# A 3x3 convolution after group normalization: rows combined by fours instead of pairs, and the residual added by an accumulating DMA within SBUF

## The chip, the cores and the metric

One core of a Trainium2 chip. The metric is the device time of one execution in microseconds, median of three runs.

## The reference

```python
x: (16, 128, 112, 112) float32; weight: (128, 128, 3, 3); bias: (128,)
def conv(x, weight, bias):
    xs = keep the 2 largest magnitudes of every 4 neighbouring channels of x, zero the others
    ws = the same for the input channels of weight
    return conv_general_dilated(xs, ws, strides (1, 1), padding ((1, 1), (1, 1))) + bias
def gn(v):            # 32 groups of 4 channels
    return (v - mean over group and pixels) / sqrt(var over group and pixels + 1e-5)
out = x + conv(gn(x), weight, bias)
```

## The kernel before

The 128 channels are the 128 partitions. An image is cut into 7 chunks of 16 rows (1792 pixels), and everything runs chunk by chunk: 112 slots, counted by t, written for each engine as a function `slot` and run by `slots` (L218), 98 of them in a loop over pairs of images and 14 unrolled. `xs` holds two whole images in float32; `x16[:, 0]` and `x16[:, 1]` hold the high and the low fp16 part of the sparse, normalized image.

The engines work at different distances ahead of the convolution of chunk t.

- **SyncE.** `move_mask` (L263) waits for the mask of chunk t+4, sends it to DRAM, issues the four DMAs of `load_block` (L258) that bring x of chunk t+5 once more, in another layout, into `xb` (partition = block of four channels and a quarter of the chunk, so that the four channels of a block lie side by side), and brings the mask back from DRAM as `mask_c`, one channel per partition. There is one `xb`, one `mask_b`, one `mask_c`.
- **ScalarE.** `absolute` (L374, L385) takes |x - mean| in place in `xb` for t+4; `high` (L387, L393) writes the high fp16 part for t+3; `add_up` (L421, L429) sums x and its square for the statistics; `keep_m1` and `keep_both` (L399, L405) copy parts of PSUM to `m16`; `evacuate` (L411, L418) moves two halves of chunk t from PSUM to `stage`, with scale and bias.
- **VectorE.** `compare` and `threshold` (L560, L574) find the second largest of four for t+4 and write the mask (L583); `sparse` (L586, L592) makes `z` = (x - mean) * mask for t+3; `low` (L595, L598) writes the low fp16 part; `combine` (L601) writes four row differences or sums to `v16` for t+2 (L607 to L610); `residual` (L612, L615) adds `stage` to `xs` for t. `keep_means`, `keep_var`, `keep_scale` and `finish_tuples` carry the statistics of the next image, in three slots of an image.
- **TensorE.** An fp32-like product is made of fp16 ones: high weight with high data for all nine taps (`main`), and corrections (low weight with high data, high weight with low data). The corrections are shared between the two rows of a pair, as in a fast FIR filter, by the pieces in `v16`. A chunk has two `QUADS`, each with two PSUM banks (even and odd rows): `first_step`, `second_step` and `last_step` (L779 to L791) issue 44 matmuls of 448 columns each, 88 a chunk. Two injections per quad (L798, L800) add `m16` back.
- **GpSimd.** Its `slot` (L358) waits until the residual of chunk t is added, issues the store of `xs` to `out`, waits until that has landed, and issues the load of the chunk two images later into the same place. These are DMAs of the software queue (q0 in the trace); SyncE's are in the hardware queue (q1).

The order on an engine is that of the code; nothing is reordered. Around the change it is, in GpSimd:

```python
pool.wait_ge(stage_free, t + 2)
pool.dma_start(out_chan[b, :, pix(s)], xs[:, p, pix(s)]).then_inc(stored[p][s], 16)
if exists(t + 2 * CHUNKS):
    pool.wait_ge(stored[p][s], 16 * (i + 1))
    pool.dma_start(xs[:, p, pix(s)], x_chan[b + 2, :, pix(s)]).then_inc(x_loaded[p][s], 16)
```

## Time and profile before

| | us |
|---|---|
| median of three runs | 2027.51 (2025.94 to 2027.9) |
| span of the profiled execution | 2017.2 |
| TensorE busy, 9979 matmuls | 1894.1 (94%) |
| VectorE busy | 1833.6 (91%) |
| ScalarE busy | 1207.9 (60%) |
| GpSimd busy | 136.2 (7%) |
| hardware DMA queue q1, share of 16 engines | 31.8% |
| software DMA queue q0, share of 16 engines | 27.4% |

The profiled execution's own device time is not recorded beside its span; the median lies 10.3 us above the span. Busy shares are averages over the whole span, in which the first 80 us prepare the weights and the first statistics, and the last 14 slots have no further x to load. A matmul's record is about 352 ns long but overlaps its neighbours, so its cost is read from busy time over count.

### The profile page before, as it was taken

Reading aid. Unit: us, or ns where it says so; the run is one execution under the profiler, and the core shown is the slowest. Engines: PE = TensorE matmul, PEld = TensorE weight load, DVE = VectorE, ACT = ScalarE, POOL = GpSimd, SP = SyncE. Lnnn points to the kernel's source line nnn. Section 1 sums busy time; section 2 is a strip of 40 time slices with the busy share of each in tenths; the row PEclk is TensorE's granted clock in tenths of the full one; section 3 lists DMA queues with packets and bytes.
Section 4 is the critical chain, followed back from the end, with each engine's and each line's share of the span. In section 5 each row is a group of like instructions: output and inputs, shape, how many; then the busy total and the mean of one; then the engine's idle time right before and its main releaser. Section 6 shows DMA issues by size and latency. Waiting matters only on the chain.

```text
span 2017.2 us, 27523 instructions
## 1 busy us (share of the span) xinstructions
PE 1894.1 (94%) x9979; PEld 971.5 (48%) x9979; DVE 1833.6 (91%) x1772; ACT 1207.9 (60%) x1348; POOL 136.2 (7%) x247
## 2 busy tenths in 40 slices
PE   0599999999999999999999999999999999999998
PEld 0244544555445545444545454445544555455554
DVE  7999998999999999999999999899999999999992
ACT  4656666666666656656666665666656666664442
POOL 4000000000000000000000000000000000000000
PEclk9799999999999999999999999999999999999999
DMA  8466666666566666666665665656666566654431
GB/s 255 144 182 186 190 192 177 190 192 187 183 186 184 190 182 187 185 181 192 191 191 182 187 191 180 191 178 192 180 185 193 185 192 185 188 177 129 139 114 73
DMA packets 173030, 362.39 MB, mean 180 GB/s; under 512 B 72032, under 2 KB 144096, under 8 KB 172896
## 3 DMA queue, kind: packets, MB, share of 16 engines
q1 hardware_dynamic: 140640, 155.00, 31.8%
q0 software_dynamic: 32256, 205.54, 27.4%
q8 instruction: 92, 1.51, 0.3%
q14 instruction: 42, 0.34, 0.1%
HBM read 232.03 MB, written 128.45 MB: 179 GB/s over the span
## 4 chain that ended last, share of the span: by engine, by line
DVE 38%; DMA 21%; issue 17%; SPq 11%; ACT 8%; PE 4%; DVEq 0%; POOL 0%; POOLq 0%; ACTq 0%
DMA xb<-x 21%; DVE mask_b L583 11%; SPq L261 10%; ACT xb L385 8%; DVE tmp L567 6%; DVE tmp L568 5%; DVE tmp L578 3%; PE banks L744 3%; DVE tmp L572 3%; DVE x L598 2%; SPq L266 1%; DVE tmp L570 1%; DVE v L608 1%; DVE v L609 1%; DVE v L610 1%
## 5 line engine op out<-in xcount | busy, mean ns | idle before, releaser
L744 PE MATMUL banks<-x,w_hi 128*128 128x444 f16 (+3 forms) x4032 | 835.1, 352 | 0.0
L744 PE MATMUL banks<-v,w_sum 128*128 128x444 f16 (+1 forms) x2688 | 583.3, 353 | 21.7 <-DVE v L610 19.3
L744 PEld LDWEIGHTS banks<-x,w_hi 128*128 128x128 f16 x4032 | 395.7, 98 | 368.2 <-issue 3.7
L385 ACT ACTIVATE xb<-xb,params 128x1792 f32<-128x1792 f32 x110 | 196.8, 1789 | 510.7 <-DMA xb<-x 505.3
L744 PEld LDWEIGHTS banks<-v,w_sum 128*128 128x128 f16 x2688 | 263.0, 99 | 264.3 <-issue 25.4
L429 ACT ACTIVATE junk<-xs,shift 128x1792 f16<-128x1792 f32 x214 | 379.7, 1774 | 7.2 <-DMA xs<-x 6.6
L744 PE MATMUL banks<-v,w_lo 128*128 128x444 f16 (+1 forms) x1344 | 328.5, 353 | 44.5 <-ACT m L408 43.1
L393 ACT ACTIVATE x<-z,params 128x1792 f16<-128x1792 f32 x112 | 200.4, 1790 | 215.8 <-DVE z L592 215.8
L744 PE MATMUL banks<-v,w_hi 128*128 128x444 f16 (+1 forms) x1344 | 328.3, 353 | 0.0
L418 ACT ACTIVATE stage<-banks,bias_s,w_pow 128x896 f32<-128x896 f32 x224 | 241.8, 1080 | 34.6 <-PE banks L800 27.5
L615 DVE TENSOR_TENSOR xs<-xs,stage 128x1792 f32<-128x1792 f32 x112 | 226.1, 2019 | 23.4 <-ACT stage L418 23.4
L598 DVE SCALAR_TENSOR_TENSOR x<-z,params,x 128x1792 f16<-128x1792 f32 x112 | 232.7, 2078 | 1.9 <-ACT x L393 1.9
L592 DVE SCALAR_TENSOR_TENSOR z<-xs,params,mask_c 128x1792 f32<-128x1792 f32 x112 | 232.9, 2079 | 0.3 <-DMA mask_c<-mask_dram 0.3
L583 DVE TENSOR_TENSOR mask_b<-xb,tmp 128x1792 uint8<-128x1792 f32 x110 | 223.9, 2036 | 3.8
L567 DVE TENSOR_TENSOR tmp<-xb 128x896 f32<-128x896 f32 x110 | 120.0, 1091 | 109.6 <-ACT xb L385 109.4
L744 PEld LDWEIGHTS banks<-v,w_lo 128*128 128x128 f16 x1344 | 124.4, 98 | 187.1 <-ACT m L408 81.4
L744 PEld LDWEIGHTS banks<-v,w_hi 128*128 128x128 f16 x1344 | 131.6, 98 | 123.0
L361 POOL DMA_DIRECT2D out<-xs x112 | 60.2, 537 | 1431.0 <-DVE xs L615 1419.4
L607 DVE TENSOR_TENSOR v<-x 128x1792 f16<-128x1792 f16 x112 | 122.3, 1092 | 22.1 <-PE banks L800 10.3
L402 ACT ACTIVATE m<-banks 128x448 f16<-128x448 f32 x224 | 120.1, 536 | 13.9 <-PE banks L744 13.6
L610 DVE TENSOR_TENSOR v<-x 128x1792 f16<-128x1792 f16 x112 | 121.5, 1085 | 0.0
L608 DVE TENSOR_TENSOR v<-x 128x1792 f16<-128x1792 f16 x112 | 121.5, 1085 | 0.0
(84 smaller groups left out, 1027.5 us busy)
## 6 DMA issues: line engine op xcount, KB each, us to landing
xs<-x POOLq DMA_DIRECT2D x112, 896.0 KB, 4.8
out<-xs POOLq DMA_DIRECT2D x112, 896.0 KB, 3.8
xb<-x SPq DMA_DIRECT2D x440, 224.0 KB, 4.0
mask_dram<-mask_b SPq DMA_DIRECT2D x112, 224.0 KB, 2.1
mask_c<-mask_dram SPq DMA_DIRECT2D x112, 224.0 KB, 4.2
stage<-x SPq DMA_DIRECT2D x4, 224.0 KB, 7.3
xs<-x SPq DMA_DIRECT2D x4, 224.0 KB, 7.8
v<-weight SPq DMA_DIRECT2D x1, 576.0 KB, 3.6
```

The lines of the kernel that those rows point to most:

```text
L261: sp.dma_start(dst[GROUPS * q:GROUPS * (q + 1), :, :], x_block[b, :, :, px]).then_inc(done, 16)
L385: nc.scalar.activation(blk, blk, ACT.Abs, bias=params[:, p, 1:2], scale=1.0).then_inc(abs_done, 1)
L393: nc.scalar.activation(rows(0, k), z[:, :], ACT.Copy, scale=params[:, p, 2:3]).then_inc(hi_done, 1)
L418: nc.scalar.activation(dst, src, ACT.Identity, bias=bias_s[:, 0:1], scale=w_pow[:, 3:4]).then_inc(set_free, 1)
L429: nc.scalar.activation(junk[:, :], xs[:, p, pix(k)], ACT.Square if square else ACT.Identity, bias=shift[:, 0:1], scale=1.0, accum_out=sums ...
L567: V.tensor_tensor(tmp[:, 0:2, :], blk[:, 0:2, :], blk[:, 2:4, :], ALU.min).then_inc(pair_min, 1)
L583: V.tensor_tensor(mask_b[:, :, :], blk, tmp[:, 1:2, :].to_broadcast([P, BLOCK, QPIX]), ALU.is_ge).then_inc(mask_done, 1)
L592: V.scalar_tensor_tensor(out=z[:, :], in0=xs[:, p, pix(k)], scalar=params[:, p, 0:1], in1=mask_c[:, :], op0=ALU.subtract, op1=ALU.mult).th ...
L598: V.scalar_tensor_tensor(out=rows(1, k), in0=z[:, :], scalar=params[:, p, 2:3], in1=rows(0, k), op0=ALU.mult, op1=ALU.subtract).then_inc(l ...
L608: V.tensor_tensor(v16[:, ring, 1], d1, d2, ALU.add)
L615: V.tensor_tensor(xs[:, p, pix(k)], xs[:, p, pix(k)], stage[:, :, :].rearrange("p h w -> p (h w)"), ALU.add).then_inc(stage_free, 1)
L744: return nc.tensor.matmul(dst[:, :, u:v], w, src[:, :, u + dx:v + dx], start=start, stop=stop, skip_group_check=True)
```

## The change

The convolution now works on fours of rows. Row j of every four of a chunk has a PSUM bank of its own (`banks[:, unit, y]`, two units of four banks, a unit per chunk). `x16` is read directly by row (`xrow`). Shared corrections go through `s16`, the high and low part of sums of row pairs, which VectorE (`pair_sums`, `sum_low`) and ScalarE (`sum_high`) make; three differences (`ef`, `f1`, `g3`) replace `v16`; a fourth, `d16`, is the difference of two pre-products that ScalarE copies out (`keep_pre`). The shared product is copied from banks 1 and 2 to banks 0 and 3 (`seed`). 14 combined filters stand in `w_all`, made from 39 transposes. The sparse product and the high part move from three chunks ahead to two.

`stage` has two buffers. VectorE adds no residual: GpSimd issues a DMA from `stage` to `xs`, both in SBUF, that adds, and the store waits for it. The load of the chunk before is issued between the two. There are two mask areas in DRAM, and `load_block` is issued behind a wait for `z_done`.

The core of the diff:

```diff
             def move_mask(c, odd, following):
                 sp.wait_ge(mask_done, c + 1)
-                sp.dma_start(mask_out, mask_b[...]).then_inc(mask_out_done, 16)
+                sp.dma_start(mask_out[odd], mask_b[...]).then_inc(mask_out_done, 16)
+                if not isinstance(c, int) or c > 0:
+                    sp.wait_ge(z_done, c)
                 if following is not None:
                     load_block(*following, xb[:, :, :], xb_loaded)
                 sp.wait_ge(mask_out_done, 16 * (c + 1))
...
             def slot(i, b, p, s, t):                                  # GpSimd
-                pool.wait_ge(stage_free, t + 2)
+                pool.wait_ge(half_free, 2 * (t + 1) + 2)
+                pool.sem_inc(staged, 1)
+                pool.dma_start(xs[:, p, pix(s)], stage[:, unit_of(p, s), :, :].rearrange("p h w -> p (h w)"),
+                               accum_op=ALU.add).then_inc(added, 16)
+                more = exists(t + 2 * CHUNKS)
+                if (p, s) != (0, 0) and more:
+                    load_next(i, b - int(s == 0), p - int(s == 0), (s - 1) % CHUNKS)
+                pool.wait_ge(added, 16 * (t + 1))
+                pool.sem_inc(stage_free, 1)
                 pool.dma_start(out_chan[b, :, pix(s)], xs[:, p, pix(s)]).then_inc(stored[p][s], 16)
-                if exists(t + 2 * CHUNKS):
-                    pool.wait_ge(stored[p][s], 16 * (i + 1))
-                    pool.dma_start(xs[:, p, pix(s)], x_chan[b + 2, :, pix(s)]).then_inc(x_loaded[p][s], 16)
+                if (p, s) == (1, CHUNKS - 1) and more:
+                    load_next(i, b, p, s)
...
             def slot(i, b, p, s, t):                                  # ScalarE, new
+                seed(t, p, s, 0)
+                seed(t, p, s, 1)
+                if exists(t + 11):
+                    add_up(fi, fp, fk, False, before)
+                    add_up(fi, fp, fk, True, before + 1)
+                if s == 4 and exists(t + CHUNKS):
+                    square_root(b + 1)
+                if exists(t + 2):
+                    high(t + 2, *ahead(i, p, s, 2))
+                    sum_high(t + 2, *ahead(i, p, s, 2))
+                if exists(t + 1):
+                    ni, nq, nk = ahead(i, p, s, 1)
+                    keep_pre(t + 1, nq, nk)
                 if exists(t + 4):
                     absolute(t + 4, *ahead(i, p, s, 4))
                 evacuate(t, p, s, 0)
                 evacuate(t, p, s, 1)
...
             def slot(i, b, p, s, t):                                  # VectorE, new
+                compare(t + 3)
+                keep_means (s == 3), keep_var (s == 4)
+                threshold(t + 3)
+                sparse(t + 2, ...)
+                pair_sums(t + 2)
+                dve.wait_ge(corr_done, t + 1)
+                near_diffs(t + 1, nk)
+                low(t + 2, ...)
+                sum_low(t + 2, ...)
+                far_diffs(t + 1, nk, ...)
+                finish_tuples (s == 2)
+                pre_diff(t + 1)
+                keep_scale (s == 4), channel_stats and keep_shift (s == 2)
-                residual(t, s, p)
...
             def slot(i, b, p, s, t):                                  # TensorE, new
+                pe.wait_ge(pre_kept, t + 1)
+                shared_product(p, s, 0)                               # 9 matmuls each
+                shared_product(p, s, 1)
+                pe.wait_ge(seeded, 2 * t + 1)
+                pe.wait_ge(diffs_done, t + 1)
+                diff_product(p, s, 1, WNC, LNC, e_diff)               # 6 each
+                diff_product(p, s, 0, W0, L0, f1)
+                pe.wait_ge(seeded, 2 * t + 2)
+                diff_product(p, s, 2, WB, LB, f3_diff)
+                diff_product(p, s, 3, W2, L2, g3)
+                pe.wait_ge(d_done, t + 1)
+                add_pre(p, s, 0, 0)                                   # 1 each
+                add_pre(p, s, 3, 1).then_inc(corr_done, 1)
+                pe.wait_ge(half_free, 2 * t + 2)
+                pre_products(nq, nk)                                  # 12
+                main(p, s, 0, W0, -1, WB, 1)                          # 6 each
+                main(p, s, 1, WC, 0, W2, 2).then_inc(half_done, 1)
+                main(p, s, 2, W0, 1, WB, 3)
+                main(p, s, 3, WC, 2, W2, 4).then_inc(half_done, 1)
```

Where the instructions come to stand. SyncE's queue in one slot, before:

```order
L266 DMA mask_dram<-mask_b 128x1792 [waits mask_done]
L261 ISA
L261 DMA xb<-x 32x4x448
L261 ISA
L261 DMA xb<-x 32x4x448
```

and with the change:

```order
L271 DMA mask_dram<-mask_b 128x1792 [waits mask_done]
L267 ISA [waits z_done]
L267 DMA xb<-x 32x4x448
L267 ISA
L267 DMA xb<-x 32x4x448
```

The first of the four loads of `xb` stands behind a wait for the sparse product. VectorE's queue from the comparison on, before:

```order
L567 TENSOR_TENSOR tmp<-xb 128x896 [waits abs_done]
L568 TENSOR_TENSOR tmp<-xb 128x896
L570 TENSOR_TENSOR tmp<-tmp 128x448 [waits pair_min]
L572 TENSOR_TENSOR tmp<-tmp 128x448 [waits pair_max]
L588 ISA
L592 SCALAR_TENSOR_TENSOR z<-xs,params,mask_c 128x1792 [waits mask_moved]
L578 TENSOR_TENSOR tmp<-tmp 128x448 [waits min_of_max,max_of_min]
L583 TENSOR_TENSOR mask_b<-xb,tmp 128x1792 [waits thr_done]
```

and with the change:

```order
L588 TENSOR_TENSOR tmp<-xb 128x896 [waits sum_lo_done,mask_done,abs_done]
L589 TENSOR_TENSOR tmp<-xb 128x896
L591 TENSOR_TENSOR tmp<-tmp 128x448 [waits pair_min]
L593 TENSOR_TENSOR tmp<-tmp 128x448 [waits pair_max]
L598 TENSOR_TENSOR tmp<-tmp 128x448 [waits min_of_max,max_of_min]
L601 REGISTER_ALU [waits thr_done]
L602 TENSOR_TENSOR mask_b<-xb,tmp 128x1792 [waits mask_out_done]
L610 SCALAR_TENSOR_TENSOR z<-xs,params,mask_c 128x1792 [waits sum_done,lo_done,mask_moved]
```

The sparse product went from before the mask comparison to behind it. ScalarE's queue around the absolute value, before:

```order
L385 ACTIVATE xb<-xb,params 128x1792 [waits xb_loaded]
L424 ISA
L425 REGISTER_ALU [waits x_loaded15]
L428 ISA [waits shift_kept]
L429 ACTIVATE junk,sums<-xs,shift 128x1792 [waits summed]
L415 REGISTER_ALU [waits quad_done]
L418 ACTIVATE stage<-banks,bias_s,w_pow 128x2x4x112 [waits stage_free]
```

and with the change:

```order
L423 ACTIVATE kept<-banks 128x896 [waits pre_done]
L401 REGISTER_ALU
L404 ACTIVATE xb<-xb,params 128x1792 [waits xb_loaded]
L437 ACTIVATE stage<-banks,bias_s,w_pow 128x2x4x112 [waits stage_free,half_done]
L437 ACTIVATE stage<-banks,bias_s,w_pow 128x2x4x112 [waits half_done]
L427 ISA
L428 ACTIVATE banks<-banks 128x448 [waits shared_done]
```

Both evacuations now stand directly behind the absolute value of `xb`; before, a sum of x stood ahead of the first half's, and four operations between the two.

## Rows read from the trace of the kernel before

**Rows 1.** Page, the chain that ended last, shares of the span by line.

```profile
DMA xb<-x 21%; DVE mask_b L583 11%; SPq L261 10%; ACT xb L385 8%; DVE tmp L567 6%; DVE tmp L568 5%; DVE tmp L578 3%; PE banks L744 3%; DVE tmp L572 3%; DVE x L598 2%; SPq L266 1%; DVE tmp L570 1%; DVE v L608 1%; DVE v L609 1%; DVE v L610 1%
```

**Rows 2.** Chain of waits from 1014 us: start us, length us, what.

```profile
1016.78 2.04 DVE mask_b L583
...
1018.83 0.33 SPq L266
...
1019.34 0.59 SPq L261
...
1021.63 4.27 DMA xb<-x
...
1025.93 1.80 ACT xb L385
...
1027.75 1.09 DVE tmp L567
```

**Rows 3.** Timeline: start us, length us, engine, line, operation, out and in, idle before.

```profile
1010.61 0.54 POOL L361 DMA_DIRECT2D out<-xs  x1 [12.89 <-DVE xs L615]
...
1011.05 1.09 DVE L567 TENSOR_TENSOR tmp<-xb 128x896 f32<-128x896 f32 x1 [1.23 <-ACT xb L385]
...
1014.13 2.08 DVE L592 SCALAR_TENSOR_TENSOR z<-xs,params,mask_c 128x1792 f32<-128x1792 f32 x1
...
1015.17 0.53 POOL L365 DMA_DIRECT2D xs<-x  x1 [4.03 <-DMA out<-xs]
```

**Rows 4.** Groups: line, engine, operation, shapes, count, busy us, mean ns, idle before, releasers.

```profile
L418 ACT ACTIVATE stage<-banks,bias_s,w_pow 128x896 f32<-128x896 f32 x224 | 241.8, 1080 | 34.6 <-PE banks L800 27.5 <-DVE xs L615 7.1
...
L598 DVE SCALAR_TENSOR_TENSOR x<-z,params,x 128x1792 f16<-128x1792 f32 x112 | 232.7, 2078 | 1.9 <-ACT x L393 1.9
L615 DVE TENSOR_TENSOR xs<-xs,stage 128x1792 f32<-128x1792 f32 x112 | 226.1, 2019 | 23.4 <-ACT stage L418 23.4
...
L385 ACT ACTIVATE xb<-xb,params 128x1792 f32<-128x1792 f32 x110 | 196.8, 1789 | 510.7 <-DMA xb<-x 505.3 <-DVE params L537 5.4
...
L607 DVE TENSOR_TENSOR v<-x 128x1792 f16<-128x1792 f16 x112 | 122.3, 1092 | 22.1 <-PE banks L800 10.3 <-DVE tuples L527 2.8
...
L567 DVE TENSOR_TENSOR tmp<-xb 128x896 f32<-128x896 f32 x110 | 120.0, 1091 | 109.6 <-ACT xb L385 109.4
...
L541 DVE SCALAR_TENSOR_TENSOR small<-small,cstat 128x1 f32<-128x1 f32 x16 | 3.5, 220 | 0.6
```

**Rows 5.** The mask comparison in 108:1790 and 1790:1960: ns min, median, max; first and last start.

```profile
L583 DVE TENSOR_TENSOR mask_b<-xb,tmp x97: 2024/2025/2026, 114.8 to 1776.8; 128x1792 uint8<-128x1792 f32 x97
...
L583 DVE TENSOR_TENSOR mask_b<-xb,tmp x10: 2024/2025/2027, 1793.5 to 1945.7; 128x1792 uint8<-128x1792 f32 x10
```

**Rows 6.** Stretches: busy us (instructions) by engine, granted clock, DMA share, GB/s.

```profile
108.00:1790.00 1682.00, 1637.42 (x8635) 837.92 (x8633) 1563.87 (x1489) 1055.08 (x1182) 104.00 (x195) 1.00 0.62 187
1790.00:1960.00 170.00, 169.83 (x901) 87.97 (x900) 159.30 (x144) 80.66 (x90) 5.86 (x11) 1.00 0.47 138
60.00:80.00 20.00, 7.71 (x30) 3.53 (x31) 19.45 (x17) 14.68 (x15) 2.11 (x4) 0.58 0.59 214
```

**Rows 7.** Stretches of one microsecond, same columns.

```profile
1011.00:1012.00 1.00, 1.00 (x7) 0.54 (x6) 0.95 (x1) 1.00 (x2) 0.14 (x1) 1.00 0.33 136
```

**Rows 8.** DMA queues in 1011:1015, 1016:1020, 1019.3:1026.3, 21:24: packets, MB, share of engines.

```profile
q0 software_dynamic: 144, 0.92, 56.1%
...
q0 software_dynamic: 144, 0.92, 68.7%
...
q1 hardware_dynamic: 1248, 1.38, 82.3%
q0 software_dynamic: 7, 0.00, 0.1%
...
q1 hardware_dynamic: 164, 0.27, 57.1%
q0 software_dynamic: 62, 0.36, 50.8%
```

More of the change, by code:

```diff
@@ L698, in slot @@
                 if s == 2 and more:
-                    keep_means(b + 1, 1 - p, bank_set(p, s, -1))
-                if s == 3 and more:
+                    finish_tuples(b + 1, sums_before(b + 2, 0))
+                if exists(t + 1):
+                    pre_diff(t + 1)
+                if s == 4 and more:
                     keep_scale(b + 1, 1 - p)
-                if exists(t + 3):
-                    sparse(t + 3, *ahead(i, p, s, 3))
-                if exists(t + 4):
-                    threshold(t + 4)
@@ L706, in slot @@
-                if exists(t + 3):
-                    low(t + 3, *ahead(i, p, s, 3))
-                if s == 1 and more:
-                    finish_tuples(b + 1, sums_before(b + 2, 0))
-                if s == 2 and more:
-                    keep_var(b + 1, bank_set(p, s, 0))
-                if exists(t + 2):
-                    dve.wait_ge(quad_done, QUADS * (t + 1))
-                    combine(t + 2, *ahead(i, p, s, 2), t + 4 if exists(t + 3) else t + 3)
-                if s == 1 and more:
+                if s == 2 and more:
```

468 lines of the change are left out of this document (249 added, 219 removed).

## The prediction

> **What bounds the kernel now.** The page's list of busy engines would name TensorE, but the chain that ended last names something else: the load of the blocked copy of x, the mask comparison, SyncE's issue of that load and ScalarE's absolute value [rows 1]. I therefore read the chain in order of time. Per chunk it runs: the mask comparison ends, SyncE issues the mask's DMA and then four DMAs of xb, the last lands, ScalarE takes the absolute value in place, VectorE compares, and the next comparison ends [rows 2]. It is a ring, because there is one xb: chunk t+5 may not be loaded before chunk t+4's comparison has read it. One turn, from compare start to compare start, is 1027.75 - 1011.05 = 16.7 us [rows 2, 3]. By groups, ScalarE waited 505.3 us for xb and VectorE's first comparison 109.4 us for ScalarE [rows 4]: both have slack, and the ring has none.
>
> The mask comparison comes every (1776.8 - 114.8) / 96 = 17.31 us over the 97 that have loads of x beside them, and every (1945.7 - 1793.5) / 9 = 16.91 us in the last ten [rows 5]. The excess of 17.31 over a plain 16.7 is the statistics' operations, which stand inside the ring in three slots of an image. TensorE costs 169.83 / 901 = 0.1885 us per matmul where it never idles [rows 6], 16.6 us for the 88 of a chunk, so it is nearly as late as the ring: an edit that helps TensorE alone gains little.
>
> **The change part by part.** *TensorE:* 80 instead of 88 matmuls of 448 columns a chunk (18 shared, 24 for differences, 2 injections, 12 ahead, 24 main): 80 x 0.1885 = 15.1 us, 1.5 less. *VectorE:* removes the residual, 2.02, and four differences of about 1.00 apiece by start distance (1.09 long, overlapping). It adds one f16 difference of 1792 (1.0), two of 896 (0.55 each, half), one of 448 (0.35), a pair sum in f32 (as the 896-element comparison, 1.0) and a 896-element low part (half of 2.08, 1.1) [rows 4]. Old 6.0, new 4.5: 1.5 less. *ScalarE:* four copies of 448 leave; a copy of 896 into `kept16`, two of 448 within PSUM and one of 896 to `s16` come, about 1 us more. Its 505 us of waiting cover that. None of these three is on the ring, so I cost them at nothing; if the ring fell below 15.1 us, TensorE would be next.
>
> *The ring itself.* Compare, threshold and now the sparse product stand in it: `load_block` waits for `z_done` too. From compare start to mask end was 1018.82 - 1011.05 = 7.8 us with the sparse product in between [rows 2, 3]. Now the product stands behind, with the same instructions, and one wait that it used to cover is bare: 7.9 to `z_done`. The mask's own DMA is issued while SyncE would wait anyway, so the first xb issue comes 0.3 us after instead of 1019.34 - 1018.82 = 0.5. First issue to landing was 1025.93 - 1019.34 = 6.6, and the absolute value takes 1.8. Sum 7.9 + 0.3 + 6.6 + 1.8 = 16.6 us; `keep_means` and `keep_var` remain inside, five operations of at most 0.22 us an image [rows 4], 0.1 a slot. **Undisturbed ring: 16.7 us**, against 17.31. The step that decides is whether the 6.6 stay 6.6.
>
> *What now runs beside the xb load.* Before, the store's DMA was issued at 1010.61 and the x load at 1015.17, and both were through before xb began: the software queue has 0.1% of the engines during the seven microseconds of the xb load [rows 3, 8]. In the new order ScalarE evacuates both halves behind the absolute value of xb, that is, behind the end of the ring's own DMA. With S the compare start, evacuation (two of 1.08 [rows 4]) ends at S + 2.2, and only then can GpSimd issue the accumulating DMA. Its data start 1.1 us later, as the store's did (issue 1010.61, a third of the next full microsecond busy) [rows 3, 7]: S + 3.3. Call its length A. The x load of the chunk before lies behind it in the same queue, 4 x 0.687 = 2.75 us of all engines; the store waits for the sum to land (as 1015.17 stands about 1.3 us behind the store's last byte) and takes 4 x 0.561 = 2.24 us [rows 8]. So the order is accumulate, load, store, and xb's data start at S + 8.4.
>
> *What A is.* The trace has no accumulating DMA. The bound below is the copy of the same 896 KB, 2.24 us. Each element must be read from two places before it is written, which by the same row is twice 2.24 = 4.5; above that I allow 10, a rate of 90 GB/s, some four times the row. **I take 4.5**, the count of reads times the nearest row. The Trainium skill ("Collectives: The Full Stack", "The bandwidth ceiling: the fold count and why AG ≠ RS ≠ AR") says that an add inside the DMA costs through its two source reads, and gives 32.35 GB/s beside 62.28 for the copy; by its ratio of 1.93 an estimate of A is 4.3 us, and the term below would be 0.2 us smaller. No run here has shown it.
>
> *What overlap costs.* When both queues had work, at 21 to 24 us, they had 57.1% and 50.8% of the engines, together full [rows 8]: the sixteen engines are one resource. The xb load and its masks kept them busy 0.823 x 7.0 = 5.8 us of 7.0, so 1.2 us of foreign work fit in for nothing [rows 8]. With A = 4.5: accumulate S + 3.3 to 7.8, load to 10.55, store 10.55 to 12.8. Behind S + 8.4 lie 2.15 + 2.24 = 4.4 us; less 1.2, the load lands **3.2 us later**. The ring's turn is 16.7 + 3.2 = **19.9 us**, 2.6 more than 17.31. A longer turn doesn't dissolve the overlap, since all times hang on the same compare start.
>
> *Sum.* 97 slots x 2.6 = +252. The last 14 have no x load: the store stands at S + 10.2 to 12.4, 2.2 - 1.2 = 1.0 us late on 16.7, 17.7 against 16.91: +10. The start has more weight work (39 transposes for 27, nine sums on GpSimd for six), between 0 and +8 since much of it lies beside VectorE's own preparation; the end has accumulate and its landing, about 6.6, in place of the 2.0 of the last residual and its 0.4: +4. I take +8 for both. Together +270 on the profiled span of 2017.2: 2287. The median of the runs lies 10.3 us above that span (2027.5); with the same margin the time is **2298 us**.
>
> **Rivals.** *The sum in transit costs no more than a copy* (A = 2.24). Then the load ends at S + 8.3, the store at 10.5; 2.1 - 1.2 = 0.9, a turn of 17.6: +29 for 97 slots, +3 for the last, +6 at the ends, **2065 us**. For it: the store's rate shows the engines can carry 896 KB that fast. Against it: the second read.
>
> *The accumulating DMA is slow* (A = 10). Then it, the load and the store keep the software queue full through the whole xb load. At half of the engines each, as at 21 to 24 us, the xb load is 4 us late or a little more: a turn of 21.0, +359, and 20.3 in the last 14, +44, ends +14: **2445 us**. All DMA work of a slot would be 5.8 + 5.0 + 10 = 20.8 us, just what fits.
>
> *The other side: the queues do not collide where it counts.* This wants less than 1.8 us of foreign work (the slack of 1.2 and the ring's gain of 0.6) between S + 8.4 and the landing; below that point the kernel is not slower. It happens if the accumulate is fast and the load's or store's remainder slips into xb's gaps, which are widest at its start, where four issues follow each other at 0.65 us. The turn is then 16.7: -59 for 97 slots, -3 for the last, +6 at the ends, **1971 us**. For it: xb's packets are small, so its engine time may be partly waiting that others can use. Against it: 57.1% plus 50.8% at the only place where both queues meet [rows 8], and that even A = 2.24 gives 2.1 us.
>
> *TensorE's clock.* It would idle some 4.5 us of each 20. At 60 to 80 us, with 7.71 us busy of 20, the granted clock was 0.58, where in the long stretch it is 1.00, 2.4 GHz [rows 6]. At 0.5 the 80 matmuls take 30 us and would set the time, near 3400 us. At three quarters busy I give this 1 in 100 and leave it out.
>
> **How the numbers follow.** The forecast 0.42 (A of 3.5 to 6); copy-rate sum 0.24, of which 0.04 end below the old time and 0.04 within the bound; slow accumulate 0.17; no collision 0.17, of which 0.14 faster, 0.02 same, 0.01 above. A difference under 0.2%, 4 us, can't be told from none. So faster 0.18, same 0.06, slower 0.76. The range is 2000 to 2450: below it lie most of the no-collision case (0.13), above it A beyond 10 (0.06). The forecast's own range is 2200 to 2370.
>
> **What would show it.** The accumulating DMA's issue-to-landing, about 7 us, and the share of the software queue rising by A / 19.9; xb's landing after the last issue rising from 4.3 to about 7.5 us; ScalarE's wait for xb growing; VectorE and TensorE both near 75% busy; mask comparisons 19.9 us apart and 17.7 in the last ten; evacuations directly behind the absolute value. I am wrong if the comparisons are 17 us apart or less, if stores overlap xb without delaying it, or if ScalarE waits for TensorE and not for xb.

## The result and the profile after

The changed kernel takes 2304.77 us, median of four runs (2301.27 to 2315.14), against 2027.7 (2025.94 to 2028.88) for the kernel before. The ratio is 1.138, 95% interval 1.1352 to 1.1408: **slower by 277 us**. The forecast was 2298.0, range 2000 to 2450. The profiled execution took 2304.55 us with a span of 2302.9.

First the page of the changed kernel: span, engines, queues, the chain by engine and by line, three groups (with their idle time before and its releaser), and DMA issues with microseconds to landing.

```profile
span 2302.9 us, 26486 instructions
...
PE 1877.8 (82%) x9099; PEld 926.6 (40%) x9099; DVE 1678.1 (73%) x1875; ACT 1329.7 (58%) x1353; POOL 241.4 (10%) x362
...
q0 software_dynamic: 48384, 308.30, 48.7%
q1 hardware_dynamic: 140640, 155.00, 25.9%
...
DMA 36%; DVE 31%; issue 12%; SPq 9%; ACT 9%; PE 3%; DVEq 0%; POOL 0%; POOLq 0%; ACTq 0%
...
L772 PE MATMUL banks<-ef,w_all 128*128 128x444 f16 (+1 forms) x1344 | 363.3, 416 | 266.0 <-ACT banks L428 266.0
L404 ACT ACTIVATE xb<-xb,params 128x1792 f32<-128x1792 f32 x110 | 196.6, 1788 | 617.3 <-DMA xb<-x 611.8
...
L588 DVE TENSOR_TENSOR tmp<-xb 128x896 f32<-128x896 f32 x110 | 120.2, 1092 | 497.9 <-ACT xb L404 497.6
...
xs<-stage POOLq DMA_DIRECT2D x112, 896.0 KB, 7.5
out<-xs POOLq DMA_DIRECT2D x112, 896.0 KB, 8.2
xb<-x SPq DMA_DIRECT2D x440, 224.0 KB, 6.3
```

No engine is busy above 82%, and the chain is still the ring of [rows 1]: load of xb, ScalarE's absolute value, VectorE's comparison and mask, SyncE's issue. What grew is the wait for the load. ScalarE waited 505.3 us for xb before [rows 4] and 611.8 now; VectorE's first comparison waited 109.4 us for ScalarE and 497.6 now.

The mask comparison's first and last start, up to the last chunk that has a load of x beside it, and behind that:

```profile
L602 DVE TENSOR_TENSOR mask_b<-xb,tmp x98: 2024/2026/2026, 119.6 to 2068.6; 128x1792 uint8<-128x1792 f32 x98
...
L602 DVE TENSOR_TENSOR mask_b<-xb,tmp x10: 2024/2024/2026, 2068.6 to 2234.1; 128x1792 uint8<-128x1792 f32 x10
```

The turn of the ring is (2068.6 - 119.6) / 97 = **20.09 us**, and 18.39 in the last nine; before it was 17.31 and 16.91 [rows 5]. That accounts for the whole difference: 97 x 2.78 = 270, 9 x 1.48 = 13, the first of these comparisons 4.8 later, and 2.7 less behind the last (2302.9 - 2234.1 against 2017.2 - 1945.7). Together 285, and the spans differ by 285.7.

Two turns of the timeline (start, duration, engine, line, what; in brackets the idle time before):

```profile
1001.09 1.09 DVE L588 TENSOR_TENSOR tmp<-xb 128x896 f32<-128x896 f32 x1 [6.66 <-ACT xb L404]
...
1003.65 0.89 POOL L373 DMA_DIRECT2D xs<-stage  x1 [12.31 <-ACT stage L437]
...
1004.41 0.68 POOL L366 DMA_DIRECT2D xs<-x  x1
...
1009.30 2.83 SPq L267 DMA_DIRECT2D xb<-x  x4
...
1011.92 0.54 POOL L380 DMA_DIRECT2D out<-xs  x1 [6.84 <-DMA xs<-stage]
...
1020.36 1.79 ACT L404 ACTIVATE xb<-xb,params 128x1792 f32<-128x1792 f32 x1 [6.83 <-DMA xb<-x]
...
1022.18 1.09 DVE L588 TENSOR_TENSOR tmp<-xb 128x896 f32<-128x896 f32 x1 [5.61 <-ACT xb L404]
...
1039.53 1.79 ACT L404 ACTIVATE xb<-xb,params 128x1792 f32<-128x1792 f32 x1 [5.18 <-DMA xb<-x]
...
1041.35 1.09 DVE L588 TENSOR_TENSOR tmp<-xb 128x896 f32<-128x896 f32 x1 [4.56 <-ACT xb L404]
```

With S = 1001.09 the adding DMA is issued at S + 2.6, the load at S + 3.3, xb at S + 8.2 and the store at S + 10.8. Turns of 21.1 and 19.2 follow each other. From xb's first issue to the absolute value it takes 1020.36 - 1009.30 = 11.1 us, where [rows 2, 3] had 6.6. Who had the DMA engines in 1011 to 1012, and in 1015 to 1019 (queue, packets, MB, share of the sixteen engines; in the first stretch the hardware queue moved nothing):

```profile
q0 software_dynamic: 54, 0.39, 95.4%
...
q0 software_dynamic: 118, 0.84, 54.5%
q1 hardware_dynamic: 280, 0.42, 49.5%
```

Up to 1012 the adding DMA and the load keep xb out altogether, although its first part was issued at 1009.30; then the store takes half.

### The profile page after: what moved, and what is told of

Read it like the earlier page. It is cut to its first block, busy times and chain, and to the rows that moved or that the text cites. A ratio compares the mean times of both kernels' runs of the same rounds, so it can differ in the third digit from the quotient of the medians.

```text
span 2302.9 us, 26486 instructions
## 1 busy us (share of the span) xinstructions
PE 1877.8 (82%) x9099; PEld 926.6 (40%) x9099; DVE 1678.1 (73%) x1875; ACT 1329.7 (58%) x1353; POOL 241.4 (10%) x362
## 3 DMA queue, kind: packets, MB, share of 16 engines
q0 software_dynamic: 48384, 308.30, 48.7%
## 4 chain that ended last, share of the span: by engine, by line
DMA 36%; DVE 31%; issue 12%; SPq 9%; ACT 9%; PE 3%; DVEq 0%; POOL 0%; POOLq 0%; ACTq 0%
DMA xb<-x 35%; DVE z L610 10%; SPq L267 9%; ACT xb L404 8%; DVE tmp L588 5%; DVE tmp L589 5%; DVE tmp L598 3%; DVE tmp L593 3%; DVE tmp L591 3%; PE banks L772 2%; DVE mask_b L602 1%; DVE parts L530 0%; DMA xs<-x 0%; DMA xs<-stage 0%; DVEq L601 0%
## 5 line engine op out<-in xcount | busy, mean ns | idle before, releaser
L772 PE MATMUL banks<-x,w_all 128*128 128x444 f16 (+1 forms) x4032 | 784.2, 353 | 2.8 <-DVE x L620 2.8
L772 PE MATMUL banks<-ef,w_all 128*128 128x444 f16 (+1 forms) x1344 | 363.3, 416 | 266.0 <-ACT banks L428 266.0
L404 ACT ACTIVATE xb<-xb,params 128x1792 f32<-128x1792 f32 x110 | 196.6, 1788 | 617.3 <-DMA xb<-x 611.8
L772 PEld LDWEIGHTS banks<-x,w_all 128*128 128x128 f16 x4032 | 395.2, 98 | 373.5 <-DVE x L620 3.3
L588 DVE TENSOR_TENSOR tmp<-xb 128x896 f32<-128x896 f32 x110 | 120.2, 1092 | 497.9 <-ACT xb L404 497.6
L772 PE MATMUL banks<-s,w_all 128*128 128x444 f16 (+1 forms) x2016 | 413.7, 361 | 32.6 <-issue 24.2
L448 ACT ACTIVATE junk<-xs,shift 128x1792 f16<-128x1792 f32 x216 | 386.2, 1788 | 10.2 <-DMA xs<-x 6.3
L772 PEld LDWEIGHTS banks<-ef,w_all 128*128 128x128 f16 x1344 | 140.6, 111 | 448.7 <-ACT banks L428 300.5
L772 PEld LDWEIGHTS banks<-s,w_all 128*128 128x128 f16 x2016 | 200.6, 100 | 228.6 <-issue 43.1
L602 DVE TENSOR_TENSOR mask_b<-xb,tmp 128x1792 uint8<-128x1792 f32 x110 | 223.3, 2030 | 13.0
L772 PE MATMUL banks<-f,w_all 128*128 128x444 f16 (+1 forms) x672 | 201.3, 451 | 0.0
L634 DVE TENSOR_TENSOR ef<-x 128x1792 f16<-128x1792 f16 x112 | 121.8, 1088 | 51.8 <-PE banks L796 50.6
L772 PE MATMUL banks<-g,w_all 128*128 128x444 f16 (+1 forms) x672 | 145.7, 353 | 0.0
L625 DVE SCALAR_TENSOR_TENSOR s<-tmp,params,s 128x896 f16<-128x896 f32 x112 | 128.4, 1147 | 0.0
L428 ACT ACTIVATE banks<-banks 128x448 f32<-128x448 f32 x224 | 108.9, 521 | 32.2 <-PE banks L772 32.2
```

The lines of the kernel that those rows point to most:

```text
L404: nc.scalar.activation(blk, blk, ACT.Abs, bias=params[:, p, 1:2], scale=1.0).then_inc(abs_done, 1)
L448: nc.scalar.activation(junk[:, :], xs[:, p, pix(k)], ACT.Square if square else ACT.Identity, bias=shift[:, 0:1], scale=1.0, accum_out=sums ...
L588: V.tensor_tensor(tmp[:, 0:2, :], blk[:, 0:2, :], blk[:, 2:4, :], ALU.min).then_inc(pair_min, 1)
L602: V.tensor_tensor(mask_b[:, :, :], blk, tmp[:, 0:1, :].to_broadcast([P, BLOCK, QPIX]), ALU.is_ge).then_inc(mask_done, 1)
L625: V.scalar_tensor_tensor(out=s16[:, unit_of(p, k), 1], in0=s_view, scalar=params[:, p, 2:3], in1=s16[:, unit_of(p, k), 0], op0=ALU.mult, o ...
L634: V.tensor_tensor(ef[:, :, :, :], four[:, :, 1], four[:, :, 0], ALU.subtract)
```

## The experiments

Ratios are against the kernel before on the same chip (2020.6 to 2024.3 us there), with 95% intervals; kernels that ran on different chips are compared by these ratios. The turn is counted as above, from the comparisons in 108 to 1790. The experiments are called kernel 1 to kernel 12, by their headings. The sections below refer to one table, of one or two single turns near the middle of each trace (a sample, not a mean): microseconds from xb's first issue to the absolute value, the software queue's share of the DMA engines in that stretch, and the two multiplied, its work beside the xb load. The rule of the prediction is 6.6 plus that work less 1.2, and 6.6 where the work is below 1.2.

| kernel | xb issue to absolute | q0's share | its work | by the rule |
|---|---|---|---|---|
| before | 6.6 | 0.0% | 0 | 6.6 |
| evacuations first, two turns | 6.6, 9.5 | none, 45.6% | 0, 4.3 | 6.6, 9.7 |
| halved transfers, two turns | 7.6, 7.2 | 29.4%, 10.4% | 2.2, 0.7 | 7.6, 6.6 |
| no adding DMA | 7.7, 8.8 | 22.7%, 19.3% | 1.7, 1.7 | 7.1, 7.1 |
| after, two turns | 11.1, 9.1 | 50.0%, 53.0% | 5.5, 4.8 | 10.9, 10.2 |
| load last, two turns | 11.8, 8.1 | 44.2%, 42.7% | 5.2, 3.5 | 10.6, 8.9 |
| copying DMA, two turns | 11.1, 10.2 | 32.7%, 30.2% | 3.6, 3.1 | 9.0, 8.5 |
| two masks, two turns | 12.3, 10.6 | 59.2%, 61.5% | 7.3, 6.5 | 12.7, 11.9 |

### 1. Evacuations ahead of the absolute value

```diff
-                if exists(t + 4):
-                    absolute(t + 4, *ahead(i, p, s, 4))
                 evacuate(t, p, s, 0)
                 evacuate(t, p, s, 1)
+                if exists(t + 4):
+                    absolute(t + 4, *ahead(i, p, s, 4))
```

> Both evacuations stand ahead of the absolute value of xb in ScalarE's order. Theory (the software queue's work collides with the xb load because evacuation, and so the accumulating DMA, hangs on the end of that load): the accumulating DMA is issued some 3 us earlier, accumulate, load and store are over before xb's data start, xb lands about 6.6 us after its first issue again, a turn of 16.7 to 17.2 us, 1960 to 2020 us. Rival (the adding DMA is costly wherever it runs, by its total engine time): the turn stays near 20 us, above 2200 us.

2049.32 us, ratio 1.0103 [1.0083, 1.0123]. Two lines exchanged give back 255 of the 277 us, with the adding DMA and all its bytes in place. In the turn shown, the store is issued at 1003.15 and xb at 1007.08, and in 1010 to 1015 the queues had:

```profile
q1 hardware_dynamic: 889, 0.79, 71.8%
q0 software_dynamic: 15, 0.11, 10.9%
```

The turn is 17.77 (in an execution of 2066.83 us, the longest of the five); a third of the single ones are 16.5 to 16.9, the undisturbed ring of the prediction. So the theory that the place of the software queue's work costs the time holds; the one by which the adding DMA costs wherever it stands falls. The 1960 to 2020 that I gave was missed, for two reasons that can be seen. The collision is rarer, not gone: of the turns that are longer, many still have the store beside xb, as the second one in the table, where the store was issued at 1304.64 and xb at 1305.67. And there is the loop's branch, where the critical chain has (start, duration, what):

```profile
1065.43 0.04 ACT xb L404
1065.51 0.04 ACTq L229
1065.55 6.68 issue
1072.23 0.07 ACTq L229
...
1072.93 6.29 PE banks L772 x24
...
1079.60 6.83 PE banks L772 x36
```

And from ScalarE's waits (us in all, times, longest):

```profile
ACT banks L428 <- issue: 44.7, 12, 5.5
```

L229 is the back edge of the loop over image pairs, passed seven times. ScalarE stands in it for 6.7 us while nothing that the profile shows holds it, TensorE waits for the seeds of L428, the next evacuations and the absolute value wait for TensorE, and the turn is 21.8 us. Before, the same kind of idle is 1.1 us in all. Six turns of 21.6 to 23.5 us in 108 to 1790 are some 27 us together over the others' mean, an estimate, so the branch is the smaller part of what is missing.

### 2. The adding DMA made a copy

```diff
-                               accum_op=ALU.add).then_inc(added, 16)
+                               ).then_inc(added, 16)
```

> The DMA from stage to xs copies instead of adding, so the output lacks x. Theory (what counts is how much foreign work lies behind the start of xb's data): A falls from about 5 to about 2.3 us, the overlap by as much, a turn of 17.6 to 18.0, 2060 to 2110 us. Rival (the third DMA in the software queue and the store's wait for its landing cost by being there, not by length): 2200 us or more.

2293.28 us, 1.1331 [1.1311, 1.135]; turn 20.0. The expectation was wrong by 200 us. The copy lands in 3.9 us instead of 7.5 (medians) and q0's share falls from 48.7% to 37.4%, but the store, which waits for the landing, moves forward onto the start of the xb load:

```profile
1318.23 0.53 POOL L373 DMA_DIRECT2D xs<-stage  x1 [14.55 <-ACT stage L437]
1319.00 0.53 POOL L366 DMA_DIRECT2D xs<-x  x1 [0.24 <-issue]
1325.09 0.54 POOL L380 DMA_DIRECT2D out<-xs  x1 [5.56 <-DMA xs<-stage]
```

xb was issued at 1323.78 and the absolute value began at 1334.89. The table shows 3.6 us of foreign work there and 4.5 us of lateness, where the rule gives 2.4, and in the next turn 3.1 and 3.6, where it gives 1.9. The turn of 20.0 is 3.3 over the undisturbed 16.7. So A alone is not what sets the time, as my sum had it. The rival that I had named, that a third DMA costs by being there and by the store's wait for it (2200 us or more), is what came: whether the first transfer adds or copies, the store hangs behind it and meets xb. Why 3 us of work cost more than 3 here is open; foreign work near the start of xb may be dearer, but no run isolates that.

### 3. No DMA from `stage` to `xs`

Store and load still hang on the evacuation.

```diff
-                pool.dma_start(xs[:, p, pix(s)], stage[:, unit_of(p, s), :, :].rearrange("p h w -> p (h w)"),
-                               accum_op=ALU.add).then_inc(added, 16)
...
-                pool.wait_ge(added, 16 * (t + 1))
```

> No DMA from stage to xs at all; the store and the load are issued at the same point as before, and the output is x alone. Theory: load and store end at S + 8.3, before xb's data start; the undisturbed turn of 16.7 us and 1960 to 1990 us, faster than the kernel before. Rival (the convolution's new order itself, with the sparse product in the ring and bare waits, is slower): 2030 us or more.

2067.71 us, 1.0216 [1.0193, 1.024]; turn 17.88. Two transfers behind the evacuation are nearly through when xb begins (1.7 us of work in the table), and three are not. The 1960 to 1990 expected was missed by 80 us: in the two turns of the table xb is 1 to 2 us late even so. The time lies where I had put the rival, that the new order of the convolution is itself the slower one (2030 or more), and this run alone can't tell the two apart. What it does show is that, with the evacuations where the change put them, some 237 of the 277 us go with the adding DMA.

### 4. The wait for the sparse product taken off the ring

```diff
-        mask_c = sb("mask_c", [P, CPIX], U8)
+        mask_c = sb("mask_c", [P, 2, CPIX], U8)
...
-                if not isinstance(c, int) or c > 0:
-                    sp.wait_ge(z_done, c)
```

> mask_c gets two buffers, so that the load of xb needs no wait for the sparse product and is issued about 2.1 us earlier after the mask comparison; the adding DMA stays where it is. Theory of collision: xb's data now start 2 us deeper in the software queue's work, which takes back most of it: a turn of 18.7 to 20.3 us, 2150 to 2310 us. Rival (the wait for the sparse product is what lengthened the ring): the turn falls by the full 2.1 us or more, to 18.0, 2080 us or less.

2271.36 us, 1.1242 [1.1199, 1.1284]; turn 19.85. The xb load is issued 2 us earlier, and meets 6.5 to 7.3 us of the software queue's work instead of 5. The collision takes back nearly all of it, and the time is within the 2150 to 2310 expected.

### 5. The load behind the store

```diff
-                if (p, s) != (0, 0) and more:
-                    load_next(i, b - int(s == 0), p - int(s == 0), (s - 1) % CHUNKS)
                 pool.wait_ge(added, 16 * (t + 1))
                 pool.sem_inc(stage_free, 1)
                 pool.dma_start(out_chan[b, :, pix(s)], xs[:, p, pix(s)]).then_inc(stored[p][s], 16)
+                if (p, s) != (0, 0) and more:
+                    load_next(i, b - int(s == 0), p - int(s == 0), (s - 1) % CHUNKS)
```

> As changed, but GpSimd issues the load of the chunk before behind the store instead of between the adding DMA and the store. New theory, after e5 (a queue's transfer that has begun is served first, so xb pays in full for what was issued ahead of it, that is the adding DMA and the load, and only in part for the store): only the adding DMA's 5 us stand ahead of xb, the turn falls from 20.1 to about 17.5 us, 2000 to 2080 us. Rival (all foreign work behind the start of xb's data costs alike, as predicted; the order within the software queue is of no matter): the turn stays at 19.5 us or more, 2240 us or more.

2401.99 us, 1.1924 [1.186, 1.1988]. After kernel 2 I had come to think that work arriving behind xb's packets waits for them, and expected 2000 to 2080; it does not wait. xb was issued from 1306.34, the store at 1308.07 and the load at 1308.84, and in 1310 to 1315 the queues had:

```profile
q0 software_dynamic: 220, 1.46, 79.9%
q1 hardware_dynamic: 206, 0.34, 18.9%
```

The numbers of packets are nearly equal, 220 and 206, and their mean sizes are 6.6 and 1.65 KB: the queue with long packets gets four fifths of the time, although xb came first. Counts like these are what one packet from each queue in turn would give. They are those of one stretch; where the share was nearer to half, in 1015 to 1019 of the changed kernel, the counts were 118 and 280. The Trainium skill ("DMA: Bandwidth & Descriptors", "Queues, rings and completion order") says that each DMA engine goes round the queues it has work for and drains a whole packet, typically 9 to 17 descriptors, before it switches. Taking turns agrees with the stretch above; how many descriptors the trace counts as one packet, no run here shows.

Not all that this kernel loses against the changed one, some 100 us, is the collision: VectorE's first operation on a new x waits 70.3 us for the load, now issued last, where it waited 9.8, and that load has 4% of the critical chain, where it had 0%.

### 6. The same with each store and load in two halves

Kernel 5 with each store and each load as two DMAs of alternate quarter rows; 66304 packets in q0 instead of 48384, same bytes. It was meant to give them packets of 1792 bytes, as xb's are, and it does not: of the packets that replace those of 7168 bytes, the trace has 35840 of 5376 bytes (three quarter rows together) and only 7168 of 1792.

```diff
+        def by_halves(eng, dst, src, done):
+            dst, src = (v.rearrange("c (a e n) -> c e a n", a=2, e=2) for v in (dst, src))
+            for e in range(2):
+                eng.dma_start(dst[:, e], src[:, e]).then_inc(done, 16)
```

> As e8 (load behind the store), but each store and load of x goes as two DMAs of alternate quarter rows, so that their packets are 1792 bytes as xb's are, not 7168; the adding DMA keeps its packets. Theory (the sixteen engines take turns between the two queues packet by packet, so large packets starve xb: in e8 xb has 0.2 of the engines while a store or load runs): with equal packets xb has about half, and loses 2 us less per slot: 2100 to 2240 us against e8's 2402. Rival (xb waits for all foreign bytes, whatever the packet): within 2% of e8 or slower, since two more DMAs are issued, 2355 us or more.

2196.26 us, 1.0843 [1.0816, 1.087]: 206 us faster than kernel 5, and within the 2100 to 2240 expected. In 1320 to 1324:

```profile
q1 hardware_dynamic: 769, 0.60, 60.9%
q0 software_dynamic: 155, 0.69, 46.3%
```

xb now has over half of the engines, and the absolute value begins 7.6 us behind its issue. But the size of packets is not the only thing that changed. GpSimd's issues in this turn, with xb issued at 1316.24:

```profile
1318.53 1.49 POOL L265 DMA_DIRECT2D out<-xs  x2 [6.97 <-DMA xs<-stage]
1319.99 0.76 POOL L265 DMA_DIRECT2D xs<-x  x1
1325.83 0.73 POOL L265 DMA_DIRECT2D xs<-x  x1 [5.08 <-issue]
```

The second half of the load is issued at 1325.83, behind the end of xb, and over the run GpSimd stands still like this before a load for 460.3 us in 100 waits, with no releaser in the profile (5.4 us in kernel 5). So half of the load's bytes left xb's window: beside xb the software queue moved 0.71 MB in this turn and 1.84 MB in kernel 5's first. The rule of the table, which knows nothing of packet sizes, gives the 7.6 us from that work of 2.2. What the smaller packets gave by themselves no run shows.

### 7. The store issued by SyncE

```diff
+                sp.wait_ge(added, 16 * (t + 1))
+                sp.sem_inc(store_sent, 1)
+                sp.dma_start(out_chan[b, :, pix(s)], xs[:, p, pix(s)]).then_inc(stored[p][s], 16)
...
-                pool.dma_start(out_chan[b, :, pix(s)], xs[:, p, pix(s)]).then_inc(stored[p][s], 16)
```

> As changed, but the store is issued by SyncE behind the load of xb and the mask's return, in the same hardware queue; adding DMA and x load stay in the software queue. Theory: xb can no longer be cut by a store and is late only by what of the adding DMA and the load is left at its start, 2.5 us: a turn of 19.1 to 19.4 us in all slots, where the changed kernel had 19.1 and 21.7 mixed, 2170 to 2230 us. Rival (stores cost nothing there, the delay is the adding DMA's and the load's alone): 2290 us or more.

2502.56 us, 1.2378 [1.2357, 1.2398], the slowest; 2170 to 2230 was expected. SyncE issues in order, so its wait for the sum now stands ahead of the next mask and the next xb. From its waits:

```profile
SPq L302 <- DMA xs<-stage: 1755.2, 112, 17.2
```

The ring has grown by a piece: absolute value, evacuation, adding DMA, SyncE, xb. The chain is 31% adding DMA and 24% xb.

### 8. VectorE's residual in place of the DMA, in kernel 1

```diff
-                pool.dma_start(xs[:, p, pix(s)], stage[:, unit_of(p, s), :, :].rearrange("p h w -> p (h w)"),
-                               accum_op=ALU.add).then_inc(added, 16)
...
+                dve.wait_ge(half_free, 2 * (t + 1) + 2)
+                V.tensor_tensor(xs[:, p, pix(s)], xs[:, p, pix(s)],
+                                stage[:, unit_of(p, s), :, :].rearrange("p h w -> p (h w)"),
+                                ALU.add).then_inc(added, 1)
```

With the adding DMA, GpSimd's order between it and the store goes too: the load is again that of the same chunk, behind the landing of its store, as in the kernel before.

> Evacuations first, as e1, and the residual added by VectorE again (2.02 us at the end of its slot, two stage buffers kept), so no DMA within SBUF. If the adding DMA still costs e1 something, this is faster than e1's 2049; VectorE then has about 14.7 + 2.0 + 0.3 = 17.0 us of work a slot and becomes the bound: 17.0 to 17.5 us, 1990 to 2040 us. If e1's excess over 16.7 us comes from TensorE and the loop's back edge alone, it is no faster than e1: 2040 to 2080 us.

2045.24 us, 1.0141 [1.0115, 1.0167] on its own chip, where kernel 1 had 1.0103 [1.0083, 1.0123] on another. The intervals overlap, and if anything this kernel is the slower: once it is mostly out of xb's way, the adding DMA costs nothing over VectorE's addition, and VectorE (93% busy here, 81% in kernel 1) has the room. The time is in the 2040 to 2080 that I had given to an excess from elsewhere than the adding DMA. ScalarE's unexplained idle before the seeds is 20.6 us here and 44.7 in kernel 1; the time is not shorter for it.

### 9. and 10. Evacuations first and two masks, with the adding DMA and with VectorE

The edits of kernels 1 and 4 together, and those with the edit of kernel 8.

> e1 and e3 together: evacuations first, two mask buffers, so that the load of xb doesn't wait for the sparse product; the adding DMA stays. Theory (in e1 the ring is undisturbed in most slots): the ring falls to about 14.7 us and TensorE (15.1) and the DMA engines (5.8 + 5.0 + 5.0 = 15.8 us a slot) bound, a turn of 16.5 to 17.3 us, 1930 to 2010 us. Rival (the collision comes back as soon as xb is issued earlier, as in e3): no faster than e1, 2040 us or more.

> Evacuations first, two mask buffers, residual on VectorE: no adding DMA, shorter ring. If the ring or DMA bounded e2 (2045), this falls to VectorE's own 17.0 us a slot, 1990 to 2020 us; if ScalarE's order (absolute value behind evacuation, which waits for TensorE) bounds it, it stays at 2035 to 2060 us.

2039.13 us, 1.0085 [1.0053, 1.0117], and 2035.45, 1.0053 [1.0036, 1.007]. Both missed the gain that I had given first (1930 to 2010, and 1990 to 2020). The second has the lowest ratio of the kernels over fours of rows, though its interval overlaps that of the first, and is still 0.5% slower than the kernel before. What holds its turn at 17.55 us no run takes apart, and three things are left. Issued earlier, xb meets the store and the load again: in one turn it was issued at 1090.56, the absolute value began at 1100.72, and the software queue had 31.7% of the engines between. VectorE, with the residual back, is busy for 1592.8 of the 1682 us from 108 to 1790 and has 40% of the critical chain. And ScalarE waits 436.4 us for the sparse product and TensorE 153.7 us for the seeds of the same ScalarE, which could be a ring of these two through the seeds and evacuations.

### 11. The kernel before, with nothing but the adding DMA

Pairs of rows, one `stage`; VectorE's residual leaves, and GpSimd's order is that of the changed kernel.

```diff
-                pool.wait_ge(stage_free, t + 2)
+                pool.wait_ge(set_free, QUADS * (t + 1) + SETS)
+                pool.dma_start(xs[:, p, pix(s)], stage[:, 0, :, :].rearrange("p h w -> p (h w)"),
+                               accum_op=ALU.add).then_inc(added, 16)
+                if (p, s) != (0, 0) and more:
+                    load_next(i, b - int(s == 0), p - int(s == 0), (s - 1) % CHUNKS)
+                pool.wait_ge(added, 16 * (t + 1))
...
-                residual(t, s, p)
```

> The kernel before, in pairs, with only the residual changed: the adding DMA and the order accumulate, load, store on GpSimd, one stage buffer, no residual on VectorE. It frees 2.0 us of VectorE, which is not on the ring. In the old order of ScalarE the second evacuation stands some 9.7 us behind the compare start, when xb is already being issued, so adding DMA and load arrive behind it. Theory of arrival: xb loses little, a turn of 17.3 to 18.3 us (some of it the single stage buffer), 2020 to 2130 us. Rival (an adding DMA costs its engine time wherever it meets xb): 19.5 us or more, 2240 us or more.

2418.48 us, 1.1963 [1.1934, 1.1992]; 2020 to 2130 was expected. It shows another ring, not the collision I meant to isolate. In the critical chain:

```profile
1312.38 1.11 ACT stage L431
...
1314.99 9.96 DMA xs<-x
1324.95 0.02 issue
1324.97 0.64 DVE first_part L505
...
1325.74 1.09 DVE tmp L580
```

The load of x is issued behind the adding DMA, that behind the evacuation; the first operation on the new x waits for the load's 9.96 us, the comparison of xb stands behind it on VectorE, and in other slots ScalarE's sum over `xs` does (284.6 us of waits), with the evacuation queued behind that. xb itself had been there since 1318.33. The chain has 28% for the load of x and 11% for xb. In the changed kernel the same load takes 9.0 us and holds up almost nothing (6.3 us of ScalarE's waits, 9.8 of VectorE's); there its sums are taken a chunk later (`exists(t + 11)` against `exists(t + 12)`). So residual and queue order alone cost the pairs' kernel 20%, by a path of their own: the single `stage` is a small part of it (27.3 us of waits before the evacuation). That the fours of rows are not what is slow in the changed kernel is shown by kernels 1 and 8 to 10, which have them and are within 1.5% of the kernel before.

### 12. The kernel before, with its sparse product behind the threshold

Two mask areas, SyncE's wait for `z_done` only ahead of the last xb DMA, and:

```diff
-                if exists(t + 3):
-                    sparse(t + 3, *ahead(i, p, s, 3))
...
+                if exists(t + 3):
+                    sparse(t + 3, *ahead(i, p, s, 3))
```

> The kernel before with one part of the change alone: threshold ahead of the sparse product on VectorE, two mask areas in DRAM, and the wait for the product only ahead of the fourth xb DMA. Theory (the ring of the xb load bounds the kernel before): the ring loses 2 us and TensorE's 16.5 us for 88 matmuls bounds, 16.6 to 16.9 us a slot, 1945 to 1985 us, faster than both. Rival (TensorE and VectorE bound it and the ring only rides along): within 1% of before.

2137.01 us, 1.0565 [1.0547, 1.0583]; 1945 to 1985 was expected. The chain is 64% VectorE, and xb 3%. From VectorE's timeline:

```profile
1309.92 2.02 DVE L584 TENSOR_TENSOR mask_b<-xb,tmp 128x1792 uint8<-128x1792 f32 x1
1311.87 2.08 DVE L593 SCALAR_TENSOR_TENSOR z<-xs,params,mask_c 128x1792 f32<-128x1792 f32 x1
1315.80 2.08 DVE L599 SCALAR_TENSOR_TENSOR x<-z,params,x 128x1792 f16<-128x1792 f32 x1 [1.86 <-ACT x L394]
```

In the order before, threshold and mask comparison stood between the sparse product and the low part and covered ScalarE's high part. Now VectorE waits 1.86 us for it in every slot (202.4 us in all, 1.9 before [rows 4]), and an engine that was 91% busy has no such room. The turn is 18.39.

## Why the prediction was right, and where it was not

**Right: the bound and the mechanism.** I held that the ring of xb sets the time, that the edits of TensorE, VectorE and ScalarE cost nothing beside it, and that the software queue's work, hung on an evacuation behind the absolute value, would run into the xb load. TensorE is 82% busy and VectorE 73%, ScalarE waits for xb 611.8 us, and moving the evacuations ahead of the absolute value (kernel 1) removes 92% of the loss with all DMAs in place. Kernel 1 also frees TensorE's PSUM banks earlier, but kernel 3, which leaves ScalarE's order as it was and drops the adding DMA, removes some 85%, so it is the two together that cost. The time, 2304.77, is 0.3% from the forecast.

**The undisturbed ring, 16.7 us.** Seen as such in kernel 1, whose shortest turns are 16.5 and 16.6. Its z wait and issue at S + 8.2 are as written.

**Start of the adding DMA.** Issue at S + 2.6 instead of S + 2.2: GpSimd needs some 0.6 us behind the evacuation. The store came at S + 10.8, 0.3 behind the end I gave the load.

**A, 4.5 us.** Software queue, share by span over 112: 10.01 us after, 7.65 with a copy, 4.93 before, each with load and store in it. The adding DMA is 5.1 us and the copy 2.7, a ratio of 1.9. With kernel 3 as the base, whose load and store also meet xb (5.56), they are 4.5 and 2.1, a ratio of 2.1: these shares contain time in which packets of two queues wait for each other, so the 4.5 can't be called wrong by them. A cost of about two copies is borne out, and the Trainium skill ("Collectives: The Full Stack", "The bandwidth ceiling: the fold count and why AG ≠ RS ≠ AR"), with its 1.93, agrees; that it is the second read that costs, no run shows.

**The turn, 19.9 us.** Measured 20.09, so 270 instead of 252 for the 97 slots. In single turns the lateness was 4.5 and 2.5 against my 3.2.

**The last slots, 17.7 us.** Measured 18.39: 13 us over nine turns, against my 10. The ends cost 2.1 instead of 8.

**The margin of 10.3 us** between span and time was wrong. The changed kernel has 1.65, and the other executions of the kernel before 1.5 to 1.6, so the profiled one took some 2018.8 us, an estimate, below the lowest time recorded beside it, 2025.94. My sum was 16 us too low in the slots and ends and 9 us too high here; the near-agreement of the total is partly luck.

**TensorE's clock.** I put it at full. The granted clock over the profiled run is 0.926, and the 9099 matmuls are busy for 1877.8 us where kernel 10, at 0.97 over most of the run, has 1779.3. That can cost little here, since TensorE has 3% of the chain.

**Wrong: what the lateness depends on.** "3.2 us late" was worked out as overlap less slack, with A as the free quantity, and two rivals were A of 2.24 and A of 10. Kernel 2 refutes that step: at an A of 2.7 my working gives some 2110 (the 2065 of A = 2.24, and 97 x 0.46), and the run gave 2293. The store is a link that follows A, and in kernel 2 it was issued nearer to xb's issue, 1.3 us behind it in the turn shown and 1.0 ahead in the next, against 2.6 behind. The forecast's own A was about right, so the flaw did not show in the time; with a copy's A the same working would have been 180 us off. As a rule for a transfer whose foreign work is known, overlap less 1.2 is right within 1.7 us in the table, but for the copy's first turn, 2.1 off; as a forecast from A alone it is not.

**The rival of no collision** would have needed work that gives way. Kernel 5 shows that none does, even where xb was issued first: 79.9% of the engines went to the software queue. That turns are taken by packet, and xb's are the short ones, would explain it and is not shown apart.

**Busy shares.** VectorE and TensorE were both to be near 75% busy; VectorE is at 73% and TensorE, with its slower stretches, at 82%.

**Open.** Why the copying kernel's turns are as long as the adding one's to 0.1 us; how the 0.5 to 1.4% that remain in kernels 1, 8, 9 and 10 divide between the back edge, the collisions that are left, TensorE's clock, VectorE's work and a ring through the seeds; what the size of packets is worth by itself.

## What to carry to other kernels

Before taking work from an engine and giving it to a DMA queue, write down what the new transfer waits for and which transfer on the critical ring will be in flight when it may start; here the order of two instructions on ScalarE was worth 255 us, and once it was right the choice of who adds was worth nothing. Don't shorten one transfer and expect its time back: look at what is issued when it lands. Being issued first did not protect the ring's load (kernel 5), so keep other transfers out of its window by what they wait for. And when an edit is meant to change one thing of a transfer, count its packets and look at when each part was issued: kernel 6 changed more than it was meant to.

## What the hardware showed that I had not expected

- **An earlier issue does not keep the engines.** 220 packets of 6.6 KB had 79.9% of the engines and 206 of 1.65 KB, issued first, had 18.9% in the same five microseconds.
- **GpSimd's issue can be held back, and pieces are put together.** With stores and loads in halves, the second half of the load was issued some 5 us behind the first (460.3 us in 100 waits), and quarter rows of 1792 bytes went mostly three to a packet (5376 bytes). The profile names no releaser.
- **An adding DMA within SBUF costs about two copies.** 896 KB took 4.5 to 5.1 us of all sixteen engines against 2.1 to 2.7 for the copy, and landed 7.5 us behind its issue against 3.9.
- **ScalarE's stall at a loop's back edge.** 6.7 us at one branch with the software queue at work; 44.7 and 41.5 us in all with the adding DMA (kernels 1 and 9), 20.6 and 4.1 without it (kernels 8 and 10), 1.1 before. The profile names no releaser; that instructions arrive late is a guess.
- **TensorE's clock behind a short wait.** Stretches of two microseconds of the changed kernel, with TensorE's busy time first and the granted clock third from the end:

```profile
1000.00:1002.00 2.00, 0.00 (x0) 0.00 (x0) 0.91 (x1) 2.00 (x3) 0.00 (x0) 1.00 0.00 0
1002.00:1004.00 2.00, 0.87 (x4) 0.56 (x5) 2.00 (x4) 2.00 (x5) 0.35 (x1) 0.90 0.00 0
1004.00:1006.00 2.00, 2.00 (x7) 0.75 (x5) 1.84 (x4) 1.97 (x3) 1.09 (x2) 0.50 0.58 115
1006.00:1008.00 2.00, 2.00 (x9) 0.94 (x8) 2.00 (x2) 1.69 (x3) 0.00 (x0) 0.75 1.07 211
1008.00:1010.00 2.00, 2.00 (x13) 1.03 (x11) 1.97 (x2) 0.83 (x1) 0.00 (x0) 1.00 1.08 133
```

TensorE sat idle for some 3 to 4 us, began at full clock, and fell to 0.50, that is 1.2 GHz, for about 3 us: 7 matmuls in two microseconds instead of 13. The same came behind four of the five such waits between 1000 and 1090. With the matmuls of a chunk at 15.1 us at full clock and a turn of 20, there is room for that here. The 98 us more of busy time than in kernel 10 are what a kernel bound by TensorE would have to pay, an estimate.
